# Node stream with new instruction orders on every engine and the first norm one unit further ahead; graph layers with the terms of three tiles interleaved

## The edit

In the node stream (phase 1) all engines get a new order inside `step`. The first norm of a unit now starts seven steps ahead instead of six, the second five instead of four, and the statistics of gathered rows enter the shared chain of variances, root and scales at three steps ahead instead of two. On VectorE, `scales` moves from the end of a step to its third place and treats the step before; `edge_stats` is followed at once by `variances` of the same group. ScalarE's norms use the scales of two steps ago instead of one. Gathers, loads and stores are renumbered and reordered to match. In the layers, the tiles run one further ahead (transpose 4 tiles, projection and first term 3), and VectorE runs term 3 of tile j, term 2 of tile j+1 and term 1 of tile j+2, instead of term 3 of tile j and both terms 1 and 2 of tile j+1. No arithmetic is changed.

```diff
--- before.py
+++ after.py
@@ -30,9 +30,9 @@
 UNIT = P * J
 UNITS = -(-N // UNIT)
 LAST_UNIT = N - UNIT
-AHEAD = 6
-SECOND = 4
-EDGES = 2
+AHEAD = 7
+SECOND = 5
+EDGES = 3
 LOAD_AHEAD = 7
 TAIL = TURNS - (UNITS - 4 - LOAD_AHEAD) // 3 - 1
 BLOCKS = -(-NT // 32)
@@ -385,8 +385,7 @@
                       (w_rows[:, :], W), (headmask[:, :], consts[:, P:P + HEADS]), (att_cols[:, :], att),
                       (wl[:, :, :], w_loop.rearrange("l i o -> i l o")),
                       (bias_row[:, :, :], bias.partition_broadcast(P)))
-            for u in range(LOAD_AHEAD - AHEAD):
-                sp.dma_start(xn[u][:, :, :], unit_rows(x, u)).then_inc(n_x[u], 16)
+            sp.dma_start(xn[0][:, :, :], unit_rows(x, 0)).then_inc(n_x[0], 16)
             constants(s_later,
                       (dst_i[:, :], dst_cols), (next_i[:, :], next_dst), (type_i[:, :], type_rows),
                       (headsel[:, :], consts[:, c:c + P]), (tilesel[:, :], consts[:, c + P:c + P + 32]),
@@ -398,7 +397,7 @@
 
             def load_x(unit):
                 u, v, _ = unit
-                if in_range(u):
+                if in_range(u) and not (isinstance(u, int) and u == 0):
                     done(sp, n_x1, u - 2)
                     sp.dma_start(xn[v][:, :, :], unit_rows(x, u)).then_inc(n_x[v], 16)
 
@@ -413,6 +412,7 @@
             def a_load(place):
                 g, u, _ = place
                 if g is not None:
+                    wait(sp, a_same, g - 1)
                     sp.dma_start(col_i[u][:, :, :].rearrange("p j c -> p (j c)"),
                                  col_dst.rearrange("t c -> (t c)")[bass.ds(g * (G * P), G * P)].partition_broadcast(P))\
                         .then_inc(a_col[u], 16)
@@ -423,25 +423,30 @@
                     sp.wait_ge(a_x[u], 16 * 2 * G * (i + 1))
                     sp.dma_start(slot_rows(xd_tab, g), xg[u][:, 1, :, :]).then_inc(a_stx[u], 16)
 
-            def a_store(place):
+            def same_store(place):
                 g, u, _ = place
                 if g is not None:
                     sp.wait_ge(a_same, g + 1)
                     sp.dma_start(slot_rows(same_tab, g), same[u][:, :, :]).then_inc(a_st[u], 16)
+
+            def product_store(place):
+                g, u, _ = place
+                if g is not None:
                     sp.wait_ge(a_e0, g + 1)
                     for k in range(2):
                         sp.dma_start(slot_rows(l0_tab, g, lo=k * D, hi=(k + 1) * D), e0[u][:, k, :, 0:D]).then_inc(a_st[u], 16)
 
             def step(k, v, i):
                 at, group = places(k, v, i)
-                a_load(group(-1))
+                same_store(group(1))
+                store_unit(at(1), 0, n_h0, h0n, h_tab[0])
+                store_unit(at(1), 2, n_rows[1], h2n, h_tab[2])
                 load_x(at(LOAD_AHEAD))
-                x_store(group(-3))
                 store_unit(at(0), 3, n_out, on, out)
-                store_unit(at(2), 0, n_h0, h0n, h_tab[0])
-                store_unit(at(1), 2, n_rows[1], h2n, h_tab[2])
+                x_store(group(-2))
                 store_unit(at(1), 1, n_rows[0], h1n, h_tab[1])
-                a_store(group(0))
+                a_load(group(-3))
+                product_store(group(1))
 
             streams(sp, step)
             for k in range(4):
@@ -569,8 +574,8 @@
 
             def step(k, v, i):
                 at, group = places(k, v, i)
-                gather_x(group(-4), 0)
-                gather_x(group(-4), 1)
+                gather_x(group(-5), 0)
+                gather_x(group(-5), 1)
                 if k == 0:
                     pool.wait_ge(s_idx, 1)
                 if k >= 0:
@@ -697,17 +702,17 @@
 
             def step(k, v, i):
                 at, group = places(k, v, i)
-                before, w = k - 1, (v - 1) % 3
+                before, w = k - 2, (v - 2) % 3
+                relu_h(at(4))
+                edge_turned(group(1))
+                copy_rows(at(1), 1, 2, h2n)
+                first_norm(at(5), before, w)
+                relu_h0(at(3), before, w)
+                copy_rows(at(2), 0, 3, h1n)
                 edge_relu(group(-1), before, w)
-                relu_h0(at(3), before, w)
-                relu_h(at(5))
-                copy_rows(at(2), 0, 3, h1n)
-                roots(k, group(-2))
-                edge_product(group(0))
-                copy_rows(at(2), 1, 2, h2n)
+                edge_product(group(1))
                 copy_h0t(at(3))
-                edge_turned(group(-1))
-                first_norm(at(6), k, v)
+                roots(k - 1, group(-2))
 
             streams(act, step)
             phase_end(act, 1)
@@ -806,13 +811,13 @@
                             b = (j - 1) % UG
                             held = psum[5 + b // G][0:1, (b % G) * D:(b % G + 1) * D]
                         nc.scalar.copy(msg[j % UG][0:1, :], held).then_inc(e_carry, 1)
-                        turned(i, j + 3)
-                        first_term(i, j + 2)
-                for j in range(3):
+                        turned(i, j + 4)
+                        first_term(i, j + 3)
+                for j in range(4):
                     turned(0, j)
                 if l == 0:
                     act.wait_ge(s_coef, COEF_BLOCKS)
-                for j in range(2):
+                for j in range(3):
                     first_term(0, j)
                 turns(act, e_body, L_TURNS)
                 phase_end(act, 3 + l)
@@ -983,19 +988,19 @@
 
             def step(k, v, i):
                 at, group = places(k, v, i)
-                first_norm(at(5), k - 1, (v - 1) % 3)
-                add_x1(at(1))
+                edge_same(group(-1))
+                put_out(at(1))
+                scales(k - 1, (v - 1) % 3, group(-2))
+                first_norm(at(6), k - 1, (v - 1) % 3)
+                add_h(at(3), 0, 1)
+                add_x1(at(2))
+                add_product(at(5))
+                first_stats(at(7))
                 edge_logits(group(1))
-                edge_same(group(0))
-                first_stats(at(6))
-                add_h(at(2), 0, 1)
-                add_product(at(4))
-                second_stats(at(4))
-                add_h(at(2), 1, 7)
-                variances(k, group(-2))
+                second_stats(at(5))
                 edge_stats(group(-3))
-                put_out(at(0))
-                scales(k, v, group(-2))
+                variances(k, group(-3))
+                add_h(at(3), 1, 7)
 
             streams(dve, step, order)
             phase_end(dve, 1)
@@ -1205,7 +1210,6 @@
                         g = SLOTS_G * i + u
                         put = j % G == 1 and not (isinstance(g, int) and g == 0)
                         term(i, j, 3)
-                        term(i, j + 1, 1)
                         if put:
                             dve.wait_ge(e_carry, NT * l + G * g + 1)
                             sum_bias(g - 1, (u - 1) % SLOTS_G, i if u else i - 1)
@@ -1213,9 +1217,11 @@
                         if j % G == 2 and not (isinstance(g, int) and g == 0):
                             relu_add(g - 1, (u - 1) % SLOTS_G, i if u else i - 1)
                             add_x1(g - 1, (u - 1) % SLOTS_G, i if u else i - 1)
+                        term(i, j + 2, 1)
                 if l == 0:
                     dve.wait_ge(s_coef, COEF_BLOCKS)
                 term(0, 0, 1)
+                term(0, 1, 1)
                 term(0, 0, 2)
                 turns(dve, e_body, L_TURNS, head=2)
                 sum_bias(GROUPS - 1, SLOTS_G - 1, L_TURNS - 1)
@@ -1312,16 +1318,16 @@
 
             def step(k, v, i):
                 at, group = places(k, v, i)
+                turned_back(at(1), 1, 2)
                 through(at(2), 0, 1, n_h0t)
-                last_layer(at(0))
+                product(at(4))
+                turned_back(at(2), 0, 3)
                 through(at(2), 1, 7, n_a[0])
+                edge_products(group(1))
                 turn_h(at(5))
-                turned_back(at(2), 0, 3)
-                edge_products(group(0))
-                turned_back(at(2), 1, 2)
                 turn_h0(at(3))
-                edge_turn(group(-1))
-                product(at(5))
+                last_layer(at(1))
+                edge_turn(group(0))
 
             streams(pe, step)
             phase_end(pe, 1)
@@ -1422,8 +1428,8 @@
 
                 def e_body(i, l=l):
                     for j in range(LG):
-                        to_turn(i, j + 3)
-                        project(i, j + 2)
+                        to_turn(i, j + 4)
+                        project(i, j + 3)
                         t, u = NT * l + LG * i + j, j // G
                         if j % G == 0:
                             wait(pe, e_z, GROUPS * l + SLOTS_G * i + u - 1)
@@ -1432,9 +1438,9 @@
                         if l > 0:
                             nc.tensor.matmul(at, pairT[j % UG][:, 0:P], wl[:, l, :], start=True, stop=False)
```

(4 more changed lines are left out.)

## The computation

```python
# x: 50000 x 128; src, dst, type: 25000 edges, sorted by dst
h = relu(layernorm(x))                       # no learned scale
# layer 0, attention with self loops, 4 heads of 32
h0 = h @ W.T
alpha = leaky_relu(a_src[src] + a_dst[dst], 0.2)      # a_* = sum(h0 * att_*) per head
e = softmax of alpha over the edges of each dst
x = x + segment_sum(h0[src] * (e + 1), dst)
# three relational layers
h = relu(layernorm(x))
for l in range(3):
    W_r = sum_b comb[l][r, b] * basis[l][b]           # 8 relations, 4 bases
    out = segment_sum((h @ W_type)[src], dst) + h @ w_loop[l] + bias[l]
    h = relu(out) + h
out = x + h
```

## Where the time went without the edit

| | |
|---|---|
| time, median of 3 runs | 2534.13 us (2531.08 to 2543.56) |
| the profiled execution | 2535.37 us, span 2533.6 us |
| TensorE busy | 2069.6 us (82%) |
| VectorE busy | 1823.5 us (72%) |
| GpSimd busy | 1576.6 us (62%) |
| ScalarE busy | 1463.9 us (58%) |

### Its profile

The page is one execution under the profiler, slowest core; times in us unless marked ns, Lnnn a source line. Parts: engine busy times, 40 slices in busy tenths (PEclk is TensorE's granted clock), DMA queues, the critical chain, the costliest instruction groups (busy, mean ns, idle before and its releaser), DMA issues.

```text
span 2533.6 us, 52670 instructions
## 1 busy us (share of the span) xinstructions
PE 2069.6 (82%) x11195; PEld 1466.9 (58%) x11195; DVE 1823.5 (72%) x6053; ACT 1463.9 (58%) x4136; POOL 1576.6 (62%) x1591
## 2 busy tenths in 40 slices
PE   5877888888888884399998899979999787777774
PEld 3665666666666663288887444446666554444442
DVE  7776777777887875777775788868888675555554
ACT  4776777877887783166676555545555443333332
POOL 3655555666666667777600776647666377777776
PEclk9998999999999997699998999989999898889887
DMA  5899998987888876188896777746555443433331
GB/s 151 232 204 209 226 214 238 244 228 241 243 247 247 242 235 163 39 282 279 284 300 220 240 232 229 226 152 178 173 170 171 143 126 112 121 121 120 116 117 59
DMA packets 401263, 492.59 MB, mean 194 GB/s; under 512 B 62725, under 2 KB 319678, under 8 KB 401184
## 3 DMA queue, kind: packets, MB, share of 16 engines
q1 hardware_dynamic: 350432, 417.40, 54.6%
q0 software_dynamic: 50752, 74.36, 12.5%
HBM read 262.72 MB, written 232.82 MB: 196 GB/s over the span
## 4 chain that ended last, share of the span: by engine, by line
PE 31%; POOL 23%; issue 16%; DMA 13%; DVE 9%; ACT 4%; SPq 2%; DVEq 1%; POOLq 0%; ACTq 0%
PE banks L1420 13%; POOL xg L546 9%; POOL hT_all L546 6%; DMA xg<-in_x,dstg_i 6%; POOL out L552 6%; PE banks L1434 4%; ACT ah L620 3%; PE banks L1357 2%; PE banks L1433 2%; PE banks L1366 2%; DMA hT_all<-h_tab,src_row 2%; POOL place_tab L552 2%; DMA on<-xd_tab 2%; PE banks L1411 2%; DVE stats L874 2%
## 5 line engine op out<-in xcount | busy, mean ns | idle before, releaser
L546 POOL DMA_INDIRECT hT_all<-h_tab,src_row x594 | 572.7, 964 | 435.7 <-SPq L328 199.4
L1165 DVE SCALAR_TENSOR_TENSOR msg<-banks,coef,msg 128x128 f32<-128x128 f32 x1782 | 589.9, 348 | 337.9 <-ACT msg L795 235.1
L1420 PE MATMUL banks<-basis_sb,pairT 128*128 128x512 f32 x1188 | 645.4, 627 | 0.0
L795 ACT ACTIVATE msg<-banks,coef 128x128 f32<-128x128 f32 x594 | 218.4, 368 | 252.0 <-PE banks L1420 246.1
L546 POOL DMA_INDIRECT xg<-in_x,src_i x198 | 192.5, 972 | 251.6 <-ACT ah L620 195.3
L1270 PE MATMUL banks<-hT_all,wl 128*128 128x512 f32 x392 | 217.7, 638 | 101.4 <-DVE hT_all L940 100.3
L1433 PEld LDWEIGHTS banks<-wl,pairT 128*128 128x128 f32 x792 | 155.7, 201 | 218.5 <-issue 132.2
L808 ACT COPY msg<-banks 1x128 f32<-1x128 f32 x591 | 150.8, 255 | 219.0 <-DVE msg L1165 190.2
L1434 PEld LDWEIGHTS banks<-msg,same 128*128 128x128 f32 x1188 | 189.2, 198 | 144.4 <-ACT msg L808 93.3
L786 ACT COPY pairT<-banks 128x255 f32<-128x255 f32 (+1 forms) x594 | 194.7, 328 | 135.0 <-PE banks L1411 133.3
L1434 PE MATMUL banks<-msg,same 128*128 128x128 f32 x1188 | 246.4, 290 | 10.1 <-ACT msg L808 4.7
(11 more groups left out here) (174 smaller groups left out, 4513.6 us busy)
## 6 DMA issues: line engine op xcount, KB each, us to landing
same<-same_tab SPq DMA_DIRECT2D x264, 192.0 KB
l_tab<-e SPq DMA_DIRECT2D x132, 192.0 KB
both<-l_tab SPq DMA_DIRECT2D x66, 384.0 KB
xn<-in_x SPq DMA_DIRECT2D x98, 256.0 KB
h_tab<-h0n SPq DMA_DIRECT2D x98, 256.0 KB
h_tab<-h2n SPq DMA_DIRECT2D x98, 256.0 KB
h_tab<-h1n SPq DMA_DIRECT2D x98, 256.0 KB
out<-on SPq DMA_DIRECT2D x98, 256.0 KB
```

The source lines that it names most:

```text
L546: nc.gpsimd.indirect_dma_start(out=rows, out_offset=None, in_=table, in_offset=bass.IndirectOffsetOnAxis(ap=index, axis=0)).then_inc(ready ...
L795: nc.scalar.activation(msg[j % UG][:, :], psum[2 + j % 3][:, 0:D], ACT.Copy, scale=coef[:, l, bass.ds(LG * i + j, 1), 0]).then_inc(e_first, 1)
L1165: nc.vector.scalar_tensor_tensor(out=msg[j % UG][:, :], in0=psum[2 + j % 3][:, b * D:(b + 1) * D], scalar=coef[:, l, bass.ds(LG * i + j, 1 ...
L1420: nc.tensor.matmul(psum[2 + j % 3][:, :], pairT[j % UG][:, P:2 * P], basis_sb[:, l, :], start=True, stop=True)\
```

## A guess before measuring

The prediction took the node stream to be bound by a chain of waits closing every 27.2 us turn, with TensorE busy 23.3 us of it. Node stream 50 us and layers 8 us: 2534 - 50 - 8 = 2476 us, range 2430 to 2524.

## On the chip

Run time went down by 3.4%.

The changed kernel took 2446.66 us, median of 4 runs (2439.59 to 2453.53), beside 2533.61 us before on the same chip: ratio 0.9664, interval 0.9637 to 0.9690. The profiled spans are 2445.2 and 2533.6 us, a difference of 88.4 us.

A forecast was written before the change was run, and what follows sets the result against it.

The forecast's parts named there:

- Step 1: Node stream: VectorE's statistics of a late-landing group delay the other group's norm; GpSimd waits 4.7 us a turn for it.
- Step 2: Node stream: scales ahead of the statistics save 1.5 of 27.2 us a turn of three units, 33 turns: 50 us.
- Step 3: Layers: interleaved terms remove waits, projection covers the carry; at most some 14 of a layer's 290 us open; 8 us in all.
- Step 4: Last layer: hangs on GpSimd's 396 gathers and scatters, about 1.3 us each, and gains nothing.
- The way to the other side: Node stream: another loop, through ScalarE's late norm or load of x, 0.8 us longer per turn: 2560 us; slower 0.09.

## Looking back

### Why the prediction was right in direction and range, and short in size

The forecast was 2476 us, 2430 to 2524; the kernel took 2447 us. It expected 58 us less and the measured difference is 87 us. That it came so near is in part luck: the one move that it priced at 50 us is worth about 20 us alone, and it gave no price to the rest of the new orders.

**The main cause.** The change has two parts that add up: new orders on all engines and on SyncE's queue in the node stream, and interleaved terms in the layers, which pay in layer 0. With the node stream's part alone the kernel took 0.971 of its time before (0.967 to 0.975), and the traces before and after put 64.6 us of 88.4 us on it; layer 0 gave 24.8 us, and the rest of the kernel next to nothing. Layer 0 took 294.0 to 295.2 us in every trace with the old layers and 269.7 and 269.8 us in the two with the new ones, whatever the node stream. In the node stream the moved scales, the reordering that the prediction named, carry under a third of the gain. With only the scales moved ahead of the gathered statistics the ratio was 0.992; with SyncE's new queue order beside that, 0.991; with all orders of the node stream new, 0.971; with all orders new but the old queue, 1.065; with the whole change (0.966 as it stands, layers included) but the gathered statistics back ahead of the scales, 1.030. The orders on the engines are one schedule, and in both runs that left one engine or queue out of step the loss was larger than the whole gain.

**Step 1: GpSimd's gathers wait for a norm that stands behind the other group's landing.** Right as a mechanism: the one move that removes it cut VectorE's wait for the landing from 57.1 to 15.5 us in 400 us and gained 0.8% (0.5 to 1.0%). But it isn't the whole of it. GpSimd's own wait fell only from 68.7 to 58.6 us, and the chain then closed, in the stretch read (704 to 741 us), through SyncE's queue: the load of x stood behind the store of gathered rows, which waits for their landing, and behind eight more issues, and then took 5.75 us itself. With the new queue order beside it GpSimd's wait for the norm fell to 15.0 us, but a wait of 36.7 us for the store of gathered rows took its place, since that store now stood behind one that waits for VectorE's output sum, and the kernel gained nothing more. The chain of waits had shown the longest loop, and others of nearly its length lay under it.

**Step 2: 1.5 us a turn, 33 turns, 50 us.** The node stream gave 64.6 us, or 1.96 us a turn, but not by the move that was priced. The 50 us were for taking the scales ahead of the other group's statistics, and that move alone gained 0.8%, about 20 us of 2534. The other 45 us or so came with the new orders of the other engines and of SyncE's queue and the longer lead, to which the prediction gave no price; an over-sized term stood in for a missing one, and that the sum lies near is luck. The prediction bounded the turn by TensorE's 23.3 busy us. The stretch from 600 to 800 us did 1230 products instead of 1115, so its turn fell from 27.2 to 24.7 us (27.2 x 1115/1230), 2.5 us; before 400 us, where the DMA share went from 0.93 to 1.00, nothing was gained. The prediction spread one average over both.

**Step 3: the layers give 8 us, since TensorE is busy 95% in layer 0 and VectorE 85%, at most 14 us a layer.** This step failed in its bound. Layer 0 gave 24.8 us. In layer 0, VectorE at 85% was full: in a run that gave the layers one more tile of lead and nothing else, it was busy 172.2 us and idle 27.7 us ahead of its terms in 200 us, of which only 3.9 us are put down to anything, nearly all to its own earlier terms, and the layer took 293.9 us, as before. Interleaving three tiles cut the idle time that isn't a wait for ScalarE from 28.6 to 1.9 us, and the terms now overlap more: 472 terms instead of 414 in 200 us, each 0.34 to 0.35 us long, but with a busy time of 0.292 us a term (137.6/472) instead of 0.321 (132.7/414). And TensorE's 95% wasn't a floor: its busy time was 190.3 us for 691 products before and 198.9 us for 789 of the same mix after, 0.275 and 0.252 us each, at a granted clock of 1.00 both times. The Trainium skill (Perfetto Trace Analysis, Identifying the Most-Contended Engine) says that the busy share of matmuls is no good measure of how near TensorE is to its limit, and points to the rate of arithmetic (MFU) and to the weight loads' share instead. In layer 0 this case's trace agrees: the weight loads' share was 45% in layer 0 before (89.2 of 200 us) and 58% after (115.2 us). Layer 1 is the contrast: TensorE's busy share was 100% before and after, its weight loads' 67% and 68%, and the change gave nothing (+0.7 us), though it removed VectorE's gaps there too (33.1 us ahead of 393 terms before, 43.1 us ahead of 394 after, of which 39.9 us a wait for ScalarE). TensorE sets the pace there, and since the change in layer 0 as well: ScalarE's wait for the projections rose from 13.5 to 88.6 us in 200 us.

**Why the two halves of the layers' change need each other.** The order of the terms alone made the kernel 2.8% slower (layers 0 and 1 at 1.64 and 1.81 us a tile), because VectorE then needs a first term that ScalarE can only just have begun. The lead alone made it 0.2% slower, so the projection that now covers the carry gave nothing by itself. Together they gave 24.8 us in layer 0.

**Step 4: the last layer gains nothing.** Right: 530.8 and 528.5 us. It hangs on GpSimd's 396 gathers and scatters at about 1.3 us each. In the middle of that layer (2100 to 2400 us before) each of them took 0.99 to 1.04 us, with 0.3 us between two.

**The way to the other side,** another loop closed through ScalarE's late norm or the load of x, didn't come in this kernel, but it was a fair fear: with the old queue order, or with the gathered statistics back ahead of the scales, a turn took 30.8 and 30.7 us.

What stays open: how the remaining gain of the node stream, from 0.991 to 0.971, divides between the orders of TensorE, ScalarE and VectorE and the longer lead of the norm. They were not tried one by one; that the deeper lead pays by itself is not shown. Open too is why the node stream gained nothing between 200 and 400 us, where long stores of `e` stood in the chain (one took 15.73 us) at a DMA share of 1.00.

### What to carry to other kernels

An engine can be full when its busy time and the short gaps between its own dependent instructions fill the stretch (VectorE at 85% in layer 0); look for idle time that no other engine ended, and put independent work between the dependent instructions, with enough lead on the producers that it is ready. Then look for the next engine that is as full: in layer 1 the same cure removed the same gaps and gained nothing, since TensorE was busy all of the time. In a software pipeline with in-order engines, look at what stands ahead of each releasing instruction in its queue, the DMA queue included, and change the orders of all engines together: here one reordering alone was worth 0.8% of 2.9%, and one left behind cost more than the whole change brought. Read the turn's length per stretch before multiplying a gain by the number of turns.

### What the runs showed of the hardware

Dependent and interleaved terms of VectorE (128x128) had the same length in the trace, 344 to 347 ns. The cost of dependence stood in two other places. One is the gaps: 27.7 us idle ahead of 422 dependent terms, with nearly none of it a wait for another engine, against 1.9 us beside the waits for ScalarE ahead of 472 interleaved ones. The other is the overlap of one term with the next: the busy time was 134.4 us for the 422, 0.318 us each, and 137.6 us for the 472, 0.292 us each. Together a dependent term took 0.384 us of the engine's time and an interleaved one 0.296 us, the waits for ScalarE left out in the second.

The granted clock of TensorE was lower where the pipeline stalled. Between 600 and 800 us its mean was 1.00 and 0.99, that is the upper level of 2.4 GHz nearly throughout, in the kernels before and after, at 1115 and 1230 products. It was 0.87 and 0.89, a mean that includes time at the lower level of 1.2 GHz, in the two with turns of 30.8 and 30.7 us, at 939 and 993 products. TensorE's busy time per product was 0.169 and 0.161 us there, against 0.153 us before (158.4/939, 160.1/993 and 171.1/1115). How much of their loss is due to that was not separated.
